# The end of an attention kernel: last unit's values summed key tile by key tile, three low halves moved to VectorE, and a tail on centred weights

## The chip, the cores and the metric

The kernel runs on one core of one Trainium2 chip. The metric is the device time of one execution in microseconds (us). TensorE does matrix products and transposes, VectorE and ScalarE elementwise work and statistics, GpSimd slower elementwise work, and SyncE issues most of the DMAs. The engines run their own instruction streams and meet at semaphores.

## What is computed

`x` has 4 batches of 1024 tokens with 128 features; 16 heads of 64.

```python
x = L0_attn_x
x = x + _layernorm(_L0_attn_ref(_layernorm(x), Wq, Wkv, Wo, bo, rel_emb))
x = x + _layernorm(_L0_ffn_ref(_layernorm(x), w_freq_real, w_freq_imag, bias))

def _L0_attn_ref(x, Wq, Wkv, Wo, bo, rel_emb):      # per batch and head
    dots = einsum('bhid,bhjd->bhij', q, k) * scale + _rel_bias(rel_emb, n)
    out = einsum('bhij,bhjd->bhid', softmax(dots), v)
    return out.reshape(b, n, h * d) @ Wo + bo

def _L0_ffn_ref(x, w_freq_real, w_freq_imag, bias):
    y = real(ifft(einsum('bnd,do->bno', fft(x), w)))
    return y + bias
```

The second part is a product with one 128x128 matrix `M`, which the kernel makes at its start. Both parts are followed by a layer norm (mean taken off, divided by the root of the variance), and their input is a layer norm too.

## The kernel before

A **unit** is one head of one batch, 64 in all, numbered 0 to 63; unit 63 is the last. A unit has 8 tiles of 128 keys or queries, and an index `a` in the lists below is 8 x unit + tile, so 504 to 511 belong to unit 63. Per unit:

- `pe_pass1` and `dve_rowmax` ('1' and 'R'): scores of a query tile, bias added from `toep`, row maximum. `pe_max` and `dve_max` ('m') turn the maxima into a row that a DMA puts beside the queries.
- `pe_pass2`, `dve_near`, `act_exp`, `act_high`, `pool_low` ('2', 'N', 'E', 'H', 'L'), for each key tile: scores minus maximum into one of three 128x1024 places in PSUM (`st0`, `st1`, `pre`), the near bias, the exponential into one of the four buffers of the ring `P32`, its f16 rounding ("high half") into `PP[.., 0, :]` by ScalarE, and the rest ("low half") into `PP[.., 1, :]` by GpSimd. `act_exp(a)` waits until `pool_low(a - 4)` has given its buffer back.
- `pe_values` ('V', lines 702 to 704), for each **query tile**: 8 key tiles with 3 matmuls each (high x high, high x low, low x high), into the bank `pv`; four query tiles share it. The first query tile of a unit waits for the 8 low halves one by one. `dve_values` ('G') divides by the sum of the weights, into `O`, and frees `pv`.

Per pair of heads, `pe_transpose_out` and `act_out` ('t') and `pe_project_out` and `dve_out` ('y') turn `O` and multiply it by the pair's rows of `wos`, through the single bank `aux`, and add the result into `ys`. For batches 0 to 2 the norms and the second part are done as jobs between the units ('s', 'n', 'x', 'z', 'a'). Such a job has a GpSimd part: `pool_add` and `pool_scale`, which refines 1/sqrt by seven small instructions.

The order of each engine is written by hand: a string for one pair of heads per engine (`PE_ORDER` and its like), read once in a period by `turns`, with the index at which each letter begins. GpSimd's reads `POOL_ORDER = 'LLLLLLLLLaLLLLLLL'`: 9 low halves, a job's part, 7 low halves.

For the last batch all is done after the loops, in `pe_tail`, `dve_tail`, `act_tail` and `sp_tail`, in two halves of four tiles (`HALVES = (1, 0)`), and for each half in three rounds k = 0, 1, 2: norm of the attention's output, norm of the first sum, norm of the second part. A round is `dve_stats` (lines 504 to 513), `act_root` (540), `act_scale` (548) and, for k = 0 and 2, `dve_add` (521 and 523). Lines 575 to 582 are the transposes and the products with `M`, with `fb` added by a matmul with the identity.

`dve_first` is VectorE's work before the loops; `sp_first` loads `wos`, `fb` and `bob`. In the first periods the DVE string takes 'm' of unit 1 right before four row maxima.

## Time and profile before

| | |
|---|---|
| median of 3 runs | 1337.95 us (1337.27 to 1338.34) |
| profiled execution | 1336.29 us, of which the span 1334.5 us |
| PE busy | 1266.2 us (95%) |
| DVE, ACT, POOL busy | 1135.6, 1201.0 and 1153.9 us |
| end of the loops, of the last VectorE operation, of the span | about 1284, 1331.7 and 1334.5 us |

The profile calls TensorE PE (its weight loads PEld), VectorE DVE, ScalarE ACT, GpSimd POOL and SyncE SP; a q behind a name is the engine's DMA queue. The busy shares are those of the whole span. Stages that differ lie behind them: the loops to about 1284 us, in which PE hardly pauses, and some 50 us at the end in which it often does.

### The profile page before, as it was taken

The page shows a single profiled execution, that of the slowest core. Times are in us where ns is not written, and L with a number is a line of the kernel's source. Part 1 is how long each engine was busy: PE and PEld are TensorE (multiplying, and loading weights), DVE is VectorE, ACT ScalarE, POOL GpSimd, SP SyncE. Part 2 cuts the span into 40 slices and gives each one's busy share as a digit, 9 for nine tenths or more (in the row PEclk, how much of TensorE's full clock was granted, in tenths as well). Part 3 has the DMA queues.
Part 4 walks back from the last instruction along what each step waited for, and adds up shares of the span by engine and source line. Part 5 has one row for each costly group of instructions (what it writes and reads, how often), then busy time and mean ns, then how long its engine had stood idle before and what let it go on. Part 6 is the DMA issues. An engine that isn't in the chain of part 4 may idle for free.

```text
span 1334.5 us, 42427 instructions
## 1 busy us (share of the span) xinstructions
PE 1266.2 (95%) x17506; PEld 818.8 (61%) x17506; DVE 1135.6 (85%) x2932; ACT 1201.0 (90%) x1492; POOL 1153.9 (86%) x718
## 2 busy tenths in 40 slices
PE   4699999999999999999999999999999999999973
PEld 2256666666666666666666666666666666666663
DVE  6889999988899888898989988988989999888714
ACT  5699999999999999998999999998999999999854
POOL 8499898898889899988998999988899999988970
PEclk9899999999999999999999999999999999999977
DMA  6733222333322233332223433222333422233010
GB/s 184 192 93 87 63 65 64 92 93 93 92 65 79 60 91 92 93 89 68 69 53 93 124 93 92 68 65 54 92 92 93 124 67 68 52 92 92 2 33 16
DMA packets 69793, 109.65 MB, mean 82 GB/s; under 512 B 11008, under 2 KB 33536, under 8 KB 69600
## 3 DMA queue, kind: packets, MB, share of 16 engines
q1 hardware_dynamic: 68960, 106.08, 29.5%
q8 instruction: 138, 2.26, 0.7%
q10 hardware_dynamic: 640, 0.86, 0.3%
q14 instruction: 55, 0.45, 0.1%
HBM read 53.06 MB, written 3.24 MB: 42 GB/s over the span
## 4 chain that ended last, share of the span: by engine, by line
PE 57%; POOL 24%; ACT 10%; issue 5%; DVE 2%; SPq 2%; DMA 1%; POOLq 0%; ACTq 0%; DVEq 0%
POOL PP L862 22%; PE st L687 14%; PE pre L687 7%; PE pv L702 6%; PE pv L704 6%; PE pv L703 6%; PE st L669 4%; PE aux L727 4%; ACT PP L802 4%; PE aux L757 3%; ACT P L785 3%; PE pre L669 2%; ACT ys L838 2%; PE aux L748 2%; PE aux L738 1%
## 5 line engine op out<-in xcount | busy, mean ns | idle before, releaser
L862 POOL TENSOR_TENSOR PP<-P,PP 128x1024 f16<-128x1024 f32 x512 | 1077.8, 2136 | 124.2 <-ACT PP L802 121.1
L802 ACT ACTIVATE PP<-P 128x1024 f16<-128x1024 f32 x512 | 525.3, 1055 | 1.0
L702 PEld LDWEIGHTS pv<-V,PP 128*128 128x128 f16 x4096 | 380.6, 99 | 94.4 <-issue 61.9
L901 DVE CUSTOM_DVE_ANT_0 st<-st,toep 128x1024 f32<-128x1024 f32 x342 | 421.5, 1246 | 12.0 <-issue 10.2
L702 PE MATMUL pv<-V,PP 128*128 128x65 f16 x4096 | 422.5, 194 | 7.1 <-POOL PP L862 5.5
L703 PE MATMUL pv<-V,PP 128*128 128x64 f16 x4096 | 421.3, 194 | 0.0
L704 PE MATMUL pv<-V,PP 128*128 128x65 f16 x4096 | 420.2, 196 | 0.0
L703 PEld LDWEIGHTS pv<-V,PP 128*128 128x128 f16 x4096 | 382.5, 97 | 24.6
L704 PEld LDWEIGHTS pv<-V,PP 128*128 128x128 f16 x4096 | 382.9, 98 | 0.0
L785 ACT ACTIVATE P<-st 128x1024 f32<-128x1024 f32 x341 | 346.4, 1025 | 32.9 <-DVE st L913 21.7
L687 PE MATMUL st<-q,k 128*128 128x512 f16 x1364 | 341.5, 380 | 6.5 <-ACT P L785 4.9
L901 DVE CUSTOM_DVE_ANT_0 pre<-pre,toep 128x1024 f32<-128x1024 f32 x170 | 211.9, 1246 | 5.4 <-issue 4.8
L687 PEld LDWEIGHTS st<-q,k 128*128 128x128 f16 x1364 | 122.0, 98 | 148.2 <-ACT P L785 15.4
L785 ACT ACTIVATE P<-pre 128x1024 f32<-128x1024 f32 x171 | 175.2, 1025 | 14.3 <-DVE pre L913 9.2
L913 DVE TENSOR_TENSOR st<-st,near 128x308 f32<-128x308 f32 (+1 forms) x341 | 160.0, 469 | 32.0 <-PE st L687 28.8
L687 PE MATMUL pre<-q,k 128*128 128x512 f16 x684 | 176.0, 380 | 6.0 <-ACT P L785 4.7
L669 PE MATMUL st<-k,q 64*128 64x512 f16 x684 | 123.7, 389 | 8.9 <-DVE mcol L901 5.0
L940 DVE SCALAR_TENSOR_TENSOR loT<-aux,hiT 128x512 f16<-128x512 f32 x124 | 85.3, 688 | 35.7 <-ACT hiT L809 32.9
L687 PEld LDWEIGHTS pre<-q,k 128*128 128x128 f16 x684 | 61.0, 98 | 77.6 <-ACT P L785 11.0
L913 DVE TENSOR_TENSOR pre<-pre,near 128x308 f32<-128x308 f32 (+1 forms) x171 | 80.2, 469 | 19.4 <-PE pre L687 17.8
L809 ACT ACTIVATE hiT<-aux 128x512 f16<-128x512 f32 x124 | 73.7, 595 | 13.5 <-PE aux L727 12.2
L757 PEld LDWEIGHTS aux<-wos,OT 128*128 128x128 f32 x512 | 64.4, 191 | 16.3 <-ACT OT L823 12.0
(146 smaller groups left out, 1331.2 us busy)
## 6 DMA issues: line engine op xcount, KB each, us to landing
toep<-brow_d SPq DMA_DIRECT2D x64, 480.0 KB, 4.6
q<-hiT SPq DMA_DIRECT2D x128, 128.0 KB, 2.4
k<-hiT SPq DMA_DIRECT2D x124, 128.0 KB, 2.3
near<-erow_d SPq DMA_DIRECT2D x64, 154.0 KB, 4.4
q<-loT SPq DMA_DIRECT2D x64, 128.0 KB, 2.4
k<-loT SPq DMA_DIRECT2D x64, 128.0 KB, 2.4
k<-far_d SPq DMA_DIRECT2D x62, 64.0 KB, 2.0
ys<-L_attn_x SPq DMA_DIRECT2D x7, 512.0 KB, 5.8
```

The costliest lines, as they stand in the source:

```text
L669: last = nc.tensor.matmul(dst[:, 512 * half:512 * half + 512], high[rows, u % 4, 128 * tile:128 * tile + 128], k1[rows, u % 4, 512 * half: ...
L687: last = nc.tensor.matmul(dst[:, 512 * half:512 * half + 512], kk[:, u % 4, 128 * tile:128 * tile + 128], qq[:, u % 4, 512 * half:512 * ha ...
L702: nc.tensor.matmul(acc, PP[:, u % 2, j, 0, part], v[:, DH:2 * DH + 1], start=(j == 0), stop=False)
L703: nc.tensor.matmul(acc[:, 0:DH], PP[:, u % 2, j, 0, part], v[:, 0:DH], start=False, stop=False)
L704: last = nc.tensor.matmul(acc, PP[:, u % 2, j, 1, part], v[:, DH:2 * DH + 1], start=False, stop=(j == NT - 1))
L757: last = nc.tensor.matmul(aux[:, 128 * g:128 * g + 128], OT[:, 128 * g:128 * g + 128], wos[:, s // 2 % PAIRS, :], start=True, stop=True)
L785: nc.scalar.activation(P32[:, a % RING, :], scores(('2', a))[:, :], ACT.Exp).then_inc(exp_done, 1)
L802: nc.scalar.activation(PP[:, u % 2, j, 0, :], P32[:, a % RING, :], ACT.Copy).then_inc(ph_done, 1)
L862: nc.gpsimd.tensor_tensor(PP[:, u % 2, j, 1, :], P32[:, a % RING, :], PP[:, u % 2, j, 0, :], ALU.subtract).then_inc(lo_done, 1)
L901: nc.vector.tensor_tensor_reduce(out=banks[:, :], in0=banks[:, :], in1=toep[:, u % 3, 128 * tile:128 * tile + N], scale=1.0, scalar=-3.0e3 ...
L913: nc.vector.tensor_tensor(banks[:, lo:hi], banks[:, lo:hi], near[:, u % 4, lo - first:hi - first], ALU.add).then_inc(near_done, 1)
L940: nc.vector.scalar_tensor_tensor(out=loT[:, which, part], in0=aux[:, :], scalar=(QSCALE, KSCALE)[which] / WSCALE, in1=hiT[:, which, part], ...
```

## The change

The edits, in the order of the program:

1. `dve_first` takes the mean of each row off the intermediate `at` from which `M` is made (a `tensor_reduce` and a `scalar_tensor_tensor` for one copy).
2. A new `dve_centre` runs on VectorE right behind 'm' of unit 1. It sums the rows of `wos`, `fb`, `bob` and `M` (four `tensor_reduce`) and takes their means off (four `scalar_tensor_tensor`). `pe_project_out` waits for it. With weights centred this way, the outputs that a layer norm follows have mean zero.
3. `pool_low` ends with 508 (`KEPT` = 509). For 509 to 511 `act_exp` writes in place in PSUM, `act_high` reads from there, and the new `dve_low` makes the low half from there.
4. The job's parts of the last slots (`pool_add`, `pool_scale`, `pool_add`, `act_norm`) stand behind the loops; the last load of x now is issued ahead of the store of batch 2.
5. Unit 63's values (`pe_last_values`) go by **key tile** outside and query tile inside, with the first four query tiles summed in `pv` and the other four in `aux`.
6. Two matmuls with the identity put what the earlier heads have summed in `ys` into PSUM, and the last pair's product with `wos` adds to it there; 't' and 'y' of the last pair stand in the tail, each half with its own PSUM.
7. A round's scale is no longer a ScalarE pass: `dve_sums` multiplies and adds in one `scalar_tensor_tensor` for each tile.
8. The transposes take the unscaled first sum `x1`, the product with the centred `M` is scaled behind it, and `fb` is added in that sum, not by matmuls.
9. In two of the six rounds of statistics, ScalarE squares with an accumulated sum (`act_squares`) stand for VectorE's statistics.

```diff
+KEPT = NT * UNITS - 3
 def dve_first(dve):
-            nc.vector.tensor_copy(at, aux[:, 0:2 * D]).then_inc(at_copied, 1)
+            nc.vector.tensor_reduce(lst[:, 1, 52:54], at2, AXIS.X, ALU.add).then_inc(p_dve, 1)
...
+        def dve_centre(dve):
+            dve.wait_ge(wos_in, 16)
+            dve.wait_ge(fb_in, 32)
+            dve.wait_ge(m_copied, 1)
...
+            for a, total in rows:
+                nc.vector.tensor_reduce(total, a, AXIS.X, ALU.add).then_inc(summed, 1)
+            dve.wait_ge(summed, 4)
+            for (a, total), parts in zip(rows, (PAIRS, 1, 1, 1)):
+                nc.vector.scalar_tensor_tensor(out=a, in0=total.unsqueeze(2).to_broadcast([128, parts, D]), scalar=-1.0 / D, in1=a,
+                                               op0=ALU.mult, op1=ALU.add).then_inc(centred, 1)
...
+            def pe_last_values(pe):
+                pe.wait_ge(pv_free, 2 * LAST_U)
+                pe.wait_ge(aux_free, len(AUX))
+                for j in range(NT):
+                    if NT * LAST_U + j < KEPT:
+                        pe.wait_ge(lo_done, NT * LAST_U + j + 1)
+                    else:
+                        pe.wait_ge(low_dve, NT * LAST_U + j - KEPT + 1)
+                    for tile in range(NT):
+                        acc = (pv, aux)[tile // 4][:, (DH + 1) * (tile % 4):(DH + 1) * (tile % 4 + 1)]
...
+                    if j == NT - 3:
+                        for half in HALVES:
+                            nc.tensor.matmul(place('own', half), ident,
+                                             ys[:, last_half(LAST, half), :].rearrange("p g d -> p (g d)"),
+                                             start=True, stop=False, skip_group_check=True)
...
+            def act_squares(act, k, half, count):
...
+                    last = nc.scalar.activation(unused[:, 128 * g:128 * g + 128], src, ACT.Square, scale=D ** -0.5, accum_out=mv[:, at, 1:2]).then_inc(sq_done, 1)
...
+            def dve_low(dve, a):
+                dve.wait_ge(ph_done, a + 1)
+                high = PP[:, LAST_U % 2, a % NT, 0, :]
+                nc.vector.tensor_tensor(PP[:, LAST_U % 2, a % NT, 1, :], scores(('2', a))[:, :], high, ALU.subtract).then_inc(low_dve, 1)
...
+            def dve_sums(dve, k, half, done):
...
+                    last = nc.vector.scalar_tensor_tensor(out=to[:, g, :], in0=src[:, g, :], scalar=rs[:, groups.start + g:groups.start + g + 1],
+                                                          in1=fb[:, :] if k == 1 else add[:, g, :], op0=ALU.mult, op1=ALU.add)
+                last.then_inc(done, 1)
...
+            def dve_tail(dve):
+                for a in range(KEPT, NT * UNITS):
+                    dve_low(dve, a)
+                dve_values(dve, 2 * UNITS - 2)
+                dve.wait_ge(pv_free, 2 * UNITS - 1)
+                dve_values(dve, 2 * UNITS - 1)
+                dve.wait_ge(own_done, 1)
+                dve_spread(dve, 0, 1, 1)
+                dve_scale(dve, 0, 1, 1)
                 dve.wait_ge(fresh_in[LAST], 16)
...
+                dve_sums(dve, 0, 1, x1_ready)
...
+                dve_spread(dve, 1, 1, 2)
+                dve_scale(dve, 0, 0, 2)
+                dve_sums(dve, 0, 0, x1_ready)
...
+                dve_spread(dve, 1, 0, 3)
+                dve_scale(dve, 1, 1, 3)
+                dve.wait_ge(mixed, 1)
+                dve_sums(dve, 1, 1, z_ready)
+                dve_scale(dve, 1, 0, 4)
+                dve.wait_ge(mixed, 2)
+                dve_sums(dve, 1, 0, z_ready)
...
+                dve_spread(dve, 2, 0, 4)
+                dve_scale(dve, 2, 1, 5)
+                dve_sums(dve, 2, 1, o_ready)
+                dve_scale(dve, 2, 0, 6)
+                dve_sums(dve, 2, 0, o_ready)
...
             def act_exp(act, a):
                 act.wait_ge(near_done, a + 1)
+                if a >= KEPT:
+                    nc.scalar.activation(scores(('2', a))[:, :], scores(('2', a))[:, :], ACT.Exp).then_inc(exp_done, 1)
+                    return
```

On GpSimd, the end of its stream, first as it was and then as it is (L862 and L962 are `pool_low`, L873 and L973 `pool_add`, the small ones `pool_scale`):

```order
L862 TENSOR_TENSOR PP<-P32,PP 128x1024 x16
L873 TENSOR_TENSOR ys<-ys 128x512
L880 TENSOR_SCALAR lst<-lst 128x4
L881 TENSOR_TENSOR lst<-lst 128x4
L883 TENSOR_TENSOR lst<-lst 128x4
L885 TENSOR_SCALAR lst<-lst 128x4
L887 TENSOR_TENSOR lst<-lst 128x4
L889 TENSOR_TENSOR lst<-lst 128x4
L891 TENSOR_SCALAR lst<-lst 128x4
L862 TENSOR_TENSOR PP<-P32,PP 128x1024 x7
L873 TENSOR_TENSOR ys<-ys 128x512
```

```order
L962 TENSOR_TENSOR PP<-P32,PP 128x1024 x20
L973 TENSOR_TENSOR ys<-ys 128x512
L980 TENSOR_SCALAR lst<-lst 128x4
L981 TENSOR_TENSOR lst<-lst 128x4
L983 TENSOR_TENSOR lst<-lst 128x4
L985 TENSOR_SCALAR lst<-lst 128x4
L987 TENSOR_TENSOR lst<-lst 128x4
L989 TENSOR_TENSOR lst<-lst 128x4
L991 TENSOR_SCALAR lst<-lst 128x4
L973 TENSOR_TENSOR ys<-ys 128x512
```

The job's part moved from between `pool_low(504)` and `pool_low(505)` to the end, and three low halves are gone.

On VectorE, from the last near biases to the first statistics of the tail, first as it was and then as it is (L921 and L925, now L1022 and L1026, are `dve_values`; L624 is `dve_low`; L967 is `dve_out`):

```order
L913 TENSOR_TENSOR pre<-pre,near 128x308
L913 TENSOR_TENSOR st0<-st0,near 128x218
L921 RECIPROCAL rd<-pv 128x4
L925 TENSOR_TENSOR O<-pv,rd 128x4x64
L921 RECIPROCAL rd<-pv 128x4
L925 TENSOR_TENSOR O<-pv,rd 128x4x64
L921 RECIPROCAL rd<-pv 128x4
L925 TENSOR_TENSOR O<-pv,rd 128x4x64
L967 TENSOR_TENSOR ys<-aux,ys 128x512 x2
L504 BN_STATS stat<-ys 128x6 x4
```

```order
L1013 TENSOR_TENSOR pre<-pre,near 128x308
L1013 TENSOR_TENSOR st0<-st0,near 128x218
L1022 RECIPROCAL rd<-pv 128x4
L1026 TENSOR_TENSOR O<-pv,rd 128x4x64
L624 TENSOR_TENSOR PP<-st1,PP 128x1024
L624 TENSOR_TENSOR PP<-pre,PP 128x1024
L624 TENSOR_TENSOR PP<-st0,PP 128x1024
L1022 RECIPROCAL rd<-pv 128x4
L1026 TENSOR_TENSOR O<-pv,rd 128x4x64
L1022 RECIPROCAL rd<-aux 128x4
L1026 TENSOR_TENSOR O<-aux,rd 128x4x64
L630 BN_STATS stat<-st1 128x6 x4
```

The three low halves stand behind the last division of unit 62, and the two additions into `ys` are gone.

On VectorE near the start, behind 'm' of unit 1 (L932, now L1033), first as it was and then as it is:

```order
L932 TENSOR_SCALAR mrow<-aux 8x128
L899 MEMSET gate 128x1
L901 ISA st0,mcol<-st0,toep 128x1024
L901 ISA mcol 128x1
L899 MEMSET gate 128x1
```

```order
L1033 TENSOR_SCALAR mrow<-aux 8x128
L490 TENSOR_REDUCE lst<-wos 128x8
L490 TENSOR_REDUCE lst<-fb 128x1
L490 TENSOR_REDUCE lst<-bob 128x1
L490 TENSOR_REDUCE lst<-M 128x1
L493 SCALAR_TENSOR_TENSOR wos<-lst,wos 128x1024
L493 SCALAR_TENSOR_TENSOR fb<-lst,fb 128x128
L493 SCALAR_TENSOR_TENSOR bob<-lst,bob 128x128
L493 SCALAR_TENSOR_TENSOR M<-lst,M 128x128
L999 MEMSET gate 128x1
L1001 ISA st0,mcol<-st0,toep 128x1024
```

Eight instructions stand ahead of the four row maxima that follow.

## Rows read from the trace of the kernel before

**Rows 1.** Stretches: us, busy (x) of PE, PEld, DVE, ACT, POOL, clock, DMA share, GB/s.

```profile
60.00:100.00 40.00, 37.34 (x500) 21.50 (x501) 35.28 (x94) 36.79 (x44) 38.61 (x26) 1.00 0.29 77
...
180.00:260.00 80.00, 79.68 (x1112) 51.72 (x1111) 73.00 (x190) 76.77 (x98) 72.53 (x48) 1.00 0.29 77
...
1285.00:1292.10 7.10, 1.51 (x21) 0.94 (x21) 0.00 (x0) 3.26 (x6) 7.10 (x5) 0.69 0.00 1
...
1292.10:1302.10 10.00, 9.26 (x173) 9.10 (x174) 0.61 (x2) 0.00 (x0) 1.17 (x1) 0.54 0.39 107
...
1308.50:1331.70 23.20, 7.50 (x40) 6.94 (x40) 12.83 (x70) 11.71 (x32) 0.00 (x0) 0.71 0.03 10
```

**Rows 2.** GpSimd in order of time: start, length, operation, count [idle before <-releaser].

```profile
1272.06 2.14 POOL L862 TENSOR_TENSOR PP<-P,PP 128x1024 f16<-128x1024 f32 x1 [1.23 <-ACT PP L802]
...
1277.40 14.65 POOL L862 TENSOR_TENSOR PP<-P,PP 128x1024 f16<-128x1024 f32 x7
```

**Rows 3.** The same view for VectorE, last stretch.

```profile
1284.57 0.42 DVE L925 TENSOR_TENSOR O<-pv,rd 128x256 f32<-128x256 f32 x1
...
1308.39 0.86 DVE L504 BATCH_NORM_STATS2 stat<-ys 128x6 f32<-128x128 f32 x4
...
1330.98 0.69 DVE L523 TENSOR_TENSOR ys<-ys 128x512 f32<-128x512 f32 x1 [0.97 <-ACT ys L548]
```

**Rows 4.** The same view for ScalarE, last exponentials and high halves.

```profile
1279.63 1.02 ACT L785 ACTIVATE P<-st 128x1024 f32<-128x1024 f32 x1 [0.23 <-POOL PP L862]
...
1284.73 1.99 ACT L802 ACTIVATE PP<-P 128x1024 f16<-128x1024 f32 x2
```

**Rows 5.** Matmuls into pv alone, by stretch: us, busy (x), clock, DMA share, GB/s.

```profile
1281.20:1284.40 3.20, 3.08 (x96) 1.00 0.02 5
```

**Rows 6.** TensorE in order of time, last stretch.

```profile
1305.28 0.63 PE L748 MATMUL aux<-identity,O 128*128 128x128 f32 x4 [0.88 <-DVE ys L967]
...
1306.59 1.16 PE L757 MATMUL aux<-wos,OT 128*128 128x128 f32 x8 [0.69 <-ACT OT L823]
...
1320.62 1.12 PE L575 MATMUL st<-identity,ys 128*128 128x128 f32 x4 [2.22 <-ACT ys L548]
...
1322.38 0.63 PE L581 MATMUL pre<-M,OT 128*128 128x128 f32 x2
```

**Rows 7.** VectorE by operation and shape: busy us, mean ns of one, idle before.

```profile
L504 DVE BATCH_NORM_STATS2 stat<-ys 128x6 f32<-128x128 f32 x16 | 3.5, 279 | 0.1
...
L511 DVE RECIPROCAL stat<-stat 128x4 f32<-128x4 f32 x6 | 1.1, 178 | 1.8 <-ACT stat L540 1.8
...
L458 DVE SCALAR_TENSOR_TENSOR loT<-st,hiT 128x1024 f16<-128x1024 f32 x2 | 2.4, 1224 | 3.0 <-ACT hiT L405 3.0
...
L446 DVE TENSOR_SCALAR ys<-ys,stat 128x128 f32<-128x128 f32 x8 | 3.5, 751 | 0.0
...
L454 DVE SCALAR_TENSOR_TENSOR wl<-PP,wh 128x896 f16<-128x896 f32 x2 | 2.1, 1088 | 0.1
```

**Rows 8.** The same for ScalarE.

```profile
L540 ACT ACTIVATE stat<-stat 128x4 f32<-128x4 f32 x6 | 1.2, 202 | 7.4 <-DVE stat L509 7.4
...
L548 ACT ACTIVATE ys<-pre,stat 128x128 f32<-128x128 f32 x8 | 3.0, 456 | 0.9 <-DVE stat L513 0.9
```

**Rows 9.** VectorE in order of time, near the start.

```profile
59.78 0.27 DVE L932 TENSOR_SCALAR mrow<-aux 8x128 f16<-8x128 f32 x1
...
60.06 1.23 DVE L901 CUSTOM_DVE_ANT_0 st<-st,toep 128x1024 f32<-128x1024 f32 x1
...
64.76 0.42 DVE L913 TENSOR_TENSOR st<-st,near 128x218 f32<-128x218 f32 x1
```

**Rows 10.** The chain that ended last, near the start: start, length, what.

```profile
65.50 1.65 ACT P L785 x2
...
69.85 2.14 POOL PP L862
```

**Rows 11.** GpSimd in order of time, near the start.

```profile
13.70 12.45 POOL L326 TENSOR_SCALAR PP<-PP 32x1024 f16<-32x1024 f16 x4
```

More of the change, by code:

```diff
@@ L24 @@
 ACT = mybir.ActivationFunctionType
+AXIS = mybir.AxisListType
 f32, f16 = mybir.dt.float32, mybir.dt.float16
@@ L71 @@
 FED = {slot + 2 for slot in JOBS if JOBS[slot][0] in ('x', 1)}
-USED = {'s': set(JOBS), 'n': {slot + d for slot in JOBS for d in (0, 1)}, 'x': FED,
-        'z': {slot for slot in FED if slot >= PAIRS}, 'a': set(JOBS) | {slot + 1 for slot in ADD},
-        'X': set(ENDED.values()), 'O': {slot + PAIRS for slot in ENDED.values()}}
+FINAL = max(JOBS)
+USED = {'s': set(JOBS), 'n': {slot + d for slot in JOBS for d in (0, 1)} - {FINAL + 1}, 'x': FED,
+        'z': {slot for slot in FED if slot >= PAIRS}, 'a': (set(JOBS) | {slot + 1 for slot in ADD}) - {FINAL, FINAL + 1},
+        'X': set(ENDED.values()), 'O': {slot + PAIRS for slot in ENDED.values()} - {FINAL + 2}}
 FRESH, SPARE = (3, 3, 0), (2, 0, 1)
@@ L460, in dve_first @@
             dve.wait_ge(at_done, 1)
-            nc.vector.tensor_copy(at, aux[:, 0:2 * D]).then_inc(at_copied, 1)
+            at2 = aux[:, 0:2 * D].rearrange("p (c n) -> p c n", c=2)
+            nc.vector.tensor_reduce(lst[:, 1, 52:54], at2, AXIS.X, ALU.add).then_inc(p_dve, 1)
+            dve.wait_ge(p_dve, own + 4)
+            nc.vector.scalar_tensor_tensor(out=at.rearrange("p (c n) -> p c n", c=2),
+                                           in0=lst[:, 1, 52:54].unsqueeze(2).to_broadcast([128, 2, D]), scalar=-1.0 / D, in1=at2,
+                                           op0=ALU.mult, op1=ALU.add).then_inc(at_copied, 1)
             dve.wait_ge(high0_done, 3)
@@ L481, in build @@
         HALVES = (1, 0)
-        TURN = {(k, half): 2 * k + place for k in range(3) for place, half in enumerate(HALVES)}
-        xt1 = {1: OT[:, :], 0: Pf[:, 0:512]}
+        ot_half = {1: OT[:, :], 0: Pf[:, 0:512]}
+        xt_half = {1: Pf[:, 512:1024], 0: Pf[:, 1024:1536]}
+        unused = Pf[:, 1536:2048]
         def in_tiles(a):
@@ L537, in act_root @@
-        def act_root(act, k, half):
-            groups = last_half(LAST, half)
-            act.wait_ge(var_ready, TURN[k, half] + 1)
-            nc.scalar.activation(sd[:, groups], rs[:, groups], ACT.Sqrt).then_inc(sd_back, 1)
-        def act_scale(act, k, half):
-            groups = last_half(LAST, half)
-            act.wait_ge(scale_ready, TURN[k, half] + 1)
-            src = (ys[:, groups, :], ys[:, last_half(1, half), :], in_tiles(pre[:, 512 * half:512 * half + 512]))[k]
-            for g in range(4):
-                at = groups.start + g
-                last = nc.scalar.activation(ys[:, at, :], src[:, g, :], ACT.Identity, bias=nm[:, at:at + 1], scale=rs[:, at:at + 1])
-            last.then_inc(tail_norm, 1)
@@ L570, in pe_tail @@
-        def pe_tail(pe):
-            pe.wait_ge(fb_in, 32)
-            for place, half in enumerate(HALVES):
-                pe.wait_ge(tail_norm, TURN[1, half] + 1)
-                for g in range(4):
-                    last = nc.tensor.transpose(st[half][:, 128 * g:128 * g + 128], ys[:, LAST * NT + 4 * half + g, :], ident)
-                last.then_inc(tr1_done, 1)
-            for place, half in enumerate(HALVES):
-                pe.wait_ge(xt1_done, place + 1)
-                for g in range(4):
-                    dst = pre[:, 512 * half + 128 * g:512 * half + 128 * g + 128]
-                    nc.tensor.matmul(dst, xt1[half][:, 128 * g:128 * g + 128], M[:, :], start=True, stop=False)
-                    last = nc.tensor.matmul(dst, ident, fb[:, :], start=False, stop=True)
-                last.then_inc(z_done, 1)
@@ L754, in pe_project_out @@
                 if s == 0:
-                    pe.wait_ge(wos_in, 16)
+                    pe.wait_ge(centred, 4)
                 for g in range(4):
@@ L919, in dve_values @@
                 dve.wait_ge(pv_done, s + 1)
-                g4 = pv[:, 0:4 * (DH + 1)].rearrange("p (g c) -> p g c", g=4)
+                bank = aux if s == 2 * UNITS - 1 else pv
+                g4 = bank[:, 0:4 * (DH + 1)].rearrange("p (g c) -> p g c", g=4)
                 nc.vector.reciprocal(rd[:, :], g4[:, :, DH]).then_inc(rd_done, 1)
@@ L1084, in _ @@
                             pool_scale(pool, index)
+                pool_tail(pool)
             @block.vector
@@ L1097, in _ @@
                         dve_max(dve, index)
+                        if index == 1:
+                            dve_centre(dve)
                     elif what == 'q':
```

201 lines of the change are left out of this document (123 added, 78 removed).

## The prediction, made before the changed kernel ran

> **What bounds the kernel now.** I read the span by stretches first. From 180 to 260 us TensorE is busy 79.68 of 80 us, and VectorE 73.00, ScalarE 76.77 and GpSimd 72.53 [rows 1]; that is the steady part, bound by TensorE, and the change doesn't touch it. At both ends of it TensorE pauses: from 60 to 100 us it is busy 37.34 of 40, from 1285.0 to 1292.1 only 1.51 of 7.1, and from 1308.5 to 1331.7 7.50 of 23.2 [rows 1]. The change works at these ends, so I read them in order of time, engine by engine.
>
> The end is a chain with four links. (a) GpSimd makes low halves back to back, seven in 14.65 us, until 1292.05 [rows 2]; unit 63's values wait for them one by one, since each query tile needs all key tiles. (b) Only then can the other seven query tiles be summed; the matmuls, pausing since 1286, run at a granted clock of 0.54 of full speed and need until 1302.1 [rows 1]. (c) Transpose, product with `wos` and addition pass twice through the one bank `aux`; the first statistics start at 1308.39 [rows 3]. (d) The tail runs until 1331.67, when the last addition (0.69 us from 1330.98) ends [rows 3], and the span ends 2.8 us later with the store.
>
> **Links a and b.** GpSimd does `pool_low(504)` until 1274.20 and starts 505 at 1277.40 [rows 2]: 3.2 us of a job's part lie between, which now stand behind. 505 to 508 take 4 x 2.1 and end at about 1282.6 instead of 1285.8. The exponential of 509 stood behind GpSimd's ring (0.23 us idle, released by `PP`) [rows 4]; in place it doesn't wait, and ScalarE's two remaining pairs end at about 1285.3 instead of 1286.7 (the last two high halves, 1.99 us from 1284.73) [rows 4]. `dve_low` stands behind the division that ends at 1284.99 [rows 3]. Its shape (1024 elements from PSUM with an f16 operand) is not in the trace; nearest is `scalar_tensor_tensor` at 1.22 us [rows 7], which I take, bounds 1.1 and 2.1 (GpSimd's). The three end at 1288.6, or 1291.4 at the upper bound.
>
> TensorE starts on unit 63 at 1285.05 as before (that division frees `pv`), but now with five key tiles ready. At full clock 96 such matmuls take 3.08 us [rows 5], 0.032 each, so 192 take 6.2. The two 512-column identity matmuls in f32 are not in the trace: four of 128 columns take 1.16 with their fill [rows 6], so I take 0.9 each, bounds 0.6 and 2.0. Sum 8.0: end at **1293.0**. The late key tiles 6 and 7 are wanted from 1291.4 on, so `dve_low` is hidden, with near 3 us of cover at the value taken. The clock stays full, since the idle gap ahead is 0.7 us. ScalarE's job part (waiting on GpSimd until about 1285.9, then four scalings of 0.4 and a table load of 1.3) is through by 1288.9 and is not late for the first transposes.
>
> **Link c.** Division 0.6 for the first half, which ends 12 matmuls early (1293.2); transposes 0.63 [rows 6] to 1293.9; copy 0.6 to 1294.5; product 1.16 [rows 6] to 1295.8; the other half is one step behind on every engine and ends at 1296.8. The addition into `ys` is gone. First statistics at **1295.8** instead of 1308.39: 12.6 us earlier.
>
> **Link d, on VectorE unless said.** A set of four 128-column operations takes 0.86 when it is statistics [rows 3], 0.21 each. `dve_sums` reads a scale from memory; the only row with such operands is L446, 3.5 us for 8, 0.44 each [rows 7], and the nearest in operation and width is the statistics. I take 0.9 per set, upper bound 1.75. With 0.42 for aggregation, 0.25 for ScalarE's root (202 ns) [rows 8] and 0.25 for the reciprocal (178 ns) [rows 7]:
> - round 0, first half: statistics to 1297.1, root and reciprocal to 1297.65, sums to 1298.6. Statistics of round 1 to 1299.9. ScalarE has squared the second half by then (four scalings from PSUM are 1.5 us there, 456 ns each with overlap [rows 8]; the accumulated sum is not in the trace; 1.5 to 2.7 us, all but 0.3 hidden). Reciprocal and sums of the second half to 1301.1; its statistics to 1302.4.
> - transposes of the second half on TensorE from 1301.1: idle since 1296.8, it will have lost the full clock, as it had for the same transposes (1.12 us) [rows 6]: to 1302.2. The products with `M` are four at 0.43 apart at the half clock (0.63 us per one, overlapping) [rows 6]: 1304.1 and 1305.9. The ones with `fb` are gone.
> - sums of round 1: 1305.1 and 1306.8 (the second waits for the product); statistics of the second half to 1308.2, ScalarE's squares hidden beside them; reciprocal and sums 1309.3, then 1310.4. The store follows as before, 2.8.
>
> Span without the start: **1313.2**, 21.3 us less. At the full clock through the products, 2 us less; with sums at 0.44 each, six sets on the path, 5 us more.
>
> **The start.** `dve_centre` starts at 60.0 behind L932 [rows 9]; its loads were issued before 39 us, so its waits cost nothing. Two operations of 1024 elements at 1.13 apart (1.22 us alone) [rows 7], six of 128 at 0.2, two waits of 0.1: 3.65 us. The reductions are not in the trace; I take the rate of the others, bounds half and the same again. Queued behind it are four row maxima and the near bias at 64.76 [rows 9]. That bias ends at 65.18, and the exponential at 65.50 waits for it next; both it and GpSimd's low half at 69.85 lie on the chain that ended last [rows 10]. The slack is 0.3, so **3.3 us** are lost, bounds 1.0 and 7. Nothing gives them back: the steady part has no TensorE idle time to shrink. The reduction in `dve_first` adds 0.45 ahead of a wait of 1.9 and costs nothing.
>
> One rule speaks against this place. L454, two operands in SBUF, took 1088 ns [rows 7] from 15.8 us on, while GpSimd ran its own SBUF reads from 13.70 on [rows 11]: nothing in its length shows that one held up the other. The Trainium skill ("SBUF — State Buffer", Who interferes with whom) says that a VectorE instruction with two SBUF inputs contends with a GpSimd instruction that reads SBUF. By that rule the four centring operations would each wait for a low half; the row speaks against it, and the sum goes by the row.
>
> **Sum.** Span 1334.5 - 21.3 + 3.3 = 1316.5, that is 18.0 less. The profiled execution took 1336.29, 1.8 beyond its span, and lies 1.7 below the median of 1337.95; taking the same 18.0 off the median gives **1320.0**. This is how all times below are given.
>
> **Rivals.**
> - The early delay is absorbed. GpSimd pauses 0.66 us before 69.85 and VectorE itself pauses from 66 us on; for it, against it the chain at 65.50. 1337.95 - 21.3 = 1316.7.
> - Centring and low halves exclude each other. Four operations wait for up to one low half (2.1) each: 8.4 more, 1328.4. Against it L454's row [rows 7, 11]; for it the rule above.
> - The clock falls during unit 63's values after all, because TensorE is unevenly fed around 1266 to 1285. 192 matmuls at 0.053 and the identities doubled: 5.6 more, 1325.6. Against it: the clock was 1.0 when 96 values ran just before [rows 5].
> - Slower than before. The place is the steady part: VectorE's delayed stretch leaves it one instruction behind in its fixed order for good, and TensorE waits for it once in each pair of heads. From 60 to 1284 us there are 31 pairs of about 39.5 us. It decides from 18.0 / 31 = 0.58 us each; at 0.75 it is 23.3, 1343. Against it: VectorE idles 7.0 of 80 us in the steady part [rows 1] and catches up.
> - The change doesn't do what it says: unit 63's values still wait for the last low half. That would need `dve_low` beyond 1292, double its upper bound. Then link a and b give back up to 6 us, 1326; the clock loss would be in it.
>
> **How the numbers follow.** Forecast as summed 0.76; absorbed 0.08; centring against low halves 0.05; clock 0.04; low halves late 0.02; slower 0.03; and 0.02 for a set of small mishaps that leaves no change. What a measurement of this kernel can tell from no change is about 0.2%, 2.7 us. So faster 0.95, same 0.02, slower 0.03. The range runs from 1314.5 (2 us clock, 2.3 us of the start, some of a cheaper copy) to 1326.0 (sums at 0.44 each and a second more for accumulations); it takes in the absorbed delay, the clock and the late low halves, and leaves out the centring conflict and the slower case.
>
> **What the profile will show.** If I am right: matmuls into `pv` and `aux` without a gap from 1288.3 to 1296.3 (all after the start is 3.3 us later) at a clock of 1.0; three `dve_low` of about 1.2 us ending near 1292; first statistics near 1299 and the last sums near 1314; at about 68 us the ninth near bias, 3.3 us later than 64.76, and the ninth low half at 73.1 instead of 69.85. I am wrong if the sums take 0.4 us each, if identity matmuls take over 2 us each, if ScalarE's accumulated squares release the roots late, or if the row maxima near 60 us start less than 3 us late.

## The result

| | before | after |
|---|---|---|
| median | 1337.61 us (4 runs, 1335.20 to 1338.34) | 1326.47 us (4 runs, 1324.67 to 1327.68) |
| profiled execution | 1336.29 us | 1326.46 us |
| its span | 1334.5 us | 1324.6 us |

The ratio is 0.9923 with an interval of 0.9908 to 0.9937: the kernel is 11 us faster. The forecast was 1320.0 us with a range up to 1326.0, so the time lies just beyond the range. The sign was right and more than half of the gain came. Nearly all of the rest was lost in one place, near 60 us.

### The profile page after: what moved, and what is told of

It reads as the page before. It is cut to its first block, busy times and chain, and to the rows that moved or that the text cites. A ratio compares the mean times of both kernels' runs of the same rounds, so it can differ in the third digit from the quotient of the medians.

```text
span 1324.6 us, 42390 instructions
## 1 busy us (share of the span) xinstructions
PE 1261.9 (95%) x17494; PEld 813.5 (61%) x17494; DVE 1148.6 (87%) x2934; ACT 1195.0 (90%) x1484; POOL 1149.1 (87%) x715
## 4 chain that ended last, share of the span: by engine, by line
PE 59%; POOL 21%; ACT 10%; issue 5%; DVE 3%; SPq 2%; DMA 1%; DVEq 0%; ACTq 0%; POOLq 0%
POOL PP L962 19%; PE st L783 14%; PE pre L783 7%; PE pv L798 6%; PE pv L800 6%; PE pv L799 6%; PE aux L823 4%; PE st L765 4%; ACT PP L902 4%; PE aux L853 3%; ACT P L884 3%; PE pre L765 2%; ACT ys L938 2%; PE aux L844 2%; PE aux L834 1%
## 5 line engine op out<-in xcount | busy, mean ns | idle before, releaser
L962 POOL TENSOR_TENSOR PP<-P,PP 128x1024 f16<-128x1024 f32 x509 | 1072.6, 2139 | 134.0 <-ACT PP L902 130.8
L798 PEld LDWEIGHTS pv<-V,PP 128*128 128x128 f16 x4032 | 372.8, 99 | 86.6 <-issue 62.1
L798 PE MATMUL pv<-V,PP 128*128 128x65 f16 x4032 | 412.3, 193 | 0.0
L799 PE MATMUL pv<-V,PP 128*128 128x64 f16 x4032 | 411.1, 193 | 0.0
L800 PE MATMUL pv<-V,PP 128*128 128x65 f16 x4032 | 410.0, 195 | 0.0
L799 PEld LDWEIGHTS pv<-V,PP 128*128 128x128 f16 x4032 | 374.5, 97 | 24.6
L800 PEld LDWEIGHTS pv<-V,PP 128*128 128x128 f16 x4032 | 374.9, 97 | 0.0
L1041 DVE SCALAR_TENSOR_TENSOR loT<-aux,hiT 128x512 f16<-128x512 f32 x124 | 85.4, 689 | 35.9 <-ACT hiT L909 32.9
L783 PEld LDWEIGHTS pre<-q,k 128*128 128x128 f16 x684 | 61.5, 98 | 78.0 <-ACT P L884 10.5
L1001 DVE DVE_READ_ACCUMULATOR2_ANT mcol<- 128x1 f32 x512 | 71.6, 140 | 0.0
```

Of the source, the lines that this page charges most:

```text
L783: last = nc.tensor.matmul(dst[:, 512 * half:512 * half + 512], kk[:, u % 4, 128 * tile:128 * tile + 128], qq[:, u % 4, 512 * half:512 * ha ...
L798: nc.tensor.matmul(acc, PP[:, u % 2, j, 0, part], v[:, DH:2 * DH + 1], start=(j == 0), stop=False)
L799: nc.tensor.matmul(acc[:, 0:DH], PP[:, u % 2, j, 0, part], v[:, 0:DH], start=False, stop=False)
L800: last = nc.tensor.matmul(acc, PP[:, u % 2, j, 1, part], v[:, DH:2 * DH + 1], start=False, stop=(j == NT - 1))
L962: nc.gpsimd.tensor_tensor(PP[:, u % 2, j, 1, :], P32[:, a % RING, :], PP[:, u % 2, j, 0, :], ALU.subtract).then_inc(lo_done, 1)
L1001: nc.vector.tensor_tensor_reduce(out=banks[:, :], in0=banks[:, :], in1=toep[:, u % 3, 128 * tile:128 * tile + N], scale=1.0, scalar=-3.0e3 ...
```

## The profile after

By stretches of the kernel after, with columns as in [rows 1]:

```profile
60.00:100.00 40.00, 28.24 (x310) 14.69 (x308) 36.32 (x72) 27.33 (x34) 29.33 (x20) 0.87 0.18 50
180.00:260.00 80.00, 79.66 (x1131) 51.99 (x1130) 72.60 (x193) 76.80 (x98) 72.64 (x48) 1.00 0.32 84
1296.10:1304.20 8.10, 7.94 (x196) 6.77 (x196) 3.79 (x6) 3.13 (x6) 1.90 (x4) 1.00 0.23 67
1304.20:1324.60 20.40, 7.89 (x48) 6.80 (x48) 13.21 (x65) 6.37 (x26) 0.00 (x0) 0.78 0.09 27
```

The steady part is what it was in [rows 1]. Unit 63's values run without a pause at the full clock, in 8 us. But from 60 to 100 us TensorE is busy for 28.24 us instead of 37.34: 9.1 us have gone there. VectorE of the kernel after in order of time, near the start, answers to [rows 9]:

```profile
51.42 0.69 DVE L1041 SCALAR_TENSOR_TENSOR loT<-aux,hiT 128x512 f16<-128x512 f32 x1 [0.79 <-ACT hiT L909]
...
53.76 0.69 DVE L1041 SCALAR_TENSOR_TENSOR loT<-aux,hiT 128x512 f16<-128x512 f32 x1 [0.44 <-ACT hiT L909]
...
60.83 0.27 DVE L1033 TENSOR_SCALAR mrow<-aux 8x128 f16<-8x128 f32 x1
61.02 1.20 DVE L490 TENSOR_REDUCE lst<-wos 128x8 f32<-128x1024 f32 x1
62.15 0.26 DVE L490 TENSOR_REDUCE lst<-fb 128x1 f32<-128x128 f32 x1
...
62.84 2.12 DVE L493 SCALAR_TENSOR_TENSOR wos<-lst,wos 128x1024 f32<-128x1024 f32 x1
64.88 2.21 DVE L493 SCALAR_TENSOR_TENSOR fb<-lst,fb 128x128 f32<-128x128 f32 x1
67.01 2.20 DVE L493 SCALAR_TENSOR_TENSOR bob<-lst,bob 128x128 f32<-128x128 f32 x1
69.13 2.20 DVE L493 SCALAR_TENSOR_TENSOR M<-lst,M 128x128 f32<-128x128 f32 x1
71.27 1.22 DVE L1001 CUSTOM_DVE_ANT_0 st<-st,toep 128x1024 f32<-128x1024 f32 x1
...
75.97 0.42 DVE L1013 TENSOR_TENSOR st<-st,near 128x218 f32<-128x218 f32 x1
```

A subtraction of 128 columns takes as long as one of 1024, and each of the four takes about as long as one low half (2.13 us). `dve_centre` lasts from 61.02 to 71.27, 10.25 us instead of 3.65. The operation alone isn't what is slow: L1041, a `scalar_tensor_tensor` that reads one operand from PSUM and one from SBUF, takes 0.69 us at 51.42, before GpSimd starts at 53.40, and 0.69 at 53.76 beside its first low half. GpSimd in the same stretch, as the count and the minimum, median and maximum length in ns, first its eight low halves of the kernel after, then nine of the kernel before:

```profile
L962 POOL TENSOR_TENSOR PP<-P,PP x8: 2128/2132/3012, 53.4 to 69.0; 128x1024 f16<-128x1024 f32 x8
```

```profile
L862 POOL TENSOR_TENSOR PP<-P,PP x9: 2120/2127/2138, 52.4 to 69.9; 128x1024 f16<-128x1024 f32 x9
```

Seven are as long as ever and one takes 3.01 us: it is the one at 63.93, which began while VectorE's wide subtraction ran. Both engines pay, VectorE by far the more. ScalarE isn't the partner: its last operation before the pause ends at 66.64, and the two subtractions that start after it take 2.20 us like the one before. Its next exponential waited 9.77 us for the near bias:

```profile
76.42 1.02 ACT L884 ACTIVATE P<-st 128x1024 f32<-128x1024 f32 x1 [9.77 <-DVE st L1013]
```

The end, VectorE of the kernel after in order of time, answers to [rows 3] (1331.67 was the end of the last addition there):

```profile
1295.50 0.18 DVE L1022 RECIPROCAL rd<-pv 128x4 f32<-128x4 f32 x1 [2.52 <-PE pv L800]
...
1296.06 1.22 DVE L624 TENSOR_TENSOR PP<-st,PP 128x1024 f16<-128x1024 f32 x1
...
1303.81 0.18 DVE L1022 RECIPROCAL rd<-pv 128x4 f32<-128x4 f32 x1 [4.27 <-PE pv L544]
...
1307.04 0.89 DVE L630 BATCH_NORM_STATS2 stat<-st 128x6 f32<-128x128 f32 x4 [1.92 <-PE st L565]
...
1315.58 1.13 DVE L647 SCALAR_TENSOR_TENSOR ys<-pv,stat,fb 128x128 f32<-128x128 f32 x4 [1.60 <-PE pv L576]
...
1320.64 1.14 DVE L647 SCALAR_TENSOR_TENSOR ys<-ys,stat 128x128 f32<-128x128 f32 x4
```

From the start of unit 62's last division (1284.35 before, 1295.50 after) to the end of the span it is 50.15 us before and 29.1 after. So the tail saved **21.05 us** (21.3 forecast), and it began **11.15 us** later (3.3 forecast). 21.05 - 11.15 = 9.9, the difference of the spans. The wrong term is the one of the start.

## Experiments

Times are medians. The kernel before, run beside each, gave 1335.2 to 1337.3 us. Where only one execution was measured, this is said, and its time can't be told from another by less than the 1 to 3 us that executions of one kernel differ. GpSimd's first eight low halves start at about 53 us and take 16.8 us when nothing holds them. 'm' of unit 1 is the last row ahead of `dve_centre` in the changed kernel.

### What centring costs: left out, and only its sums kept

```diff
 # e1_no_centre
-            for a, total in rows:
-                nc.vector.tensor_reduce(total, a, AXIS.X, ALU.add).then_inc(summed, 1)
-            dve.wait_ge(summed, 4)
-            for (a, total), parts in zip(rows, (PAIRS, 1, 1, 1)):
-                nc.vector.scalar_tensor_tensor(out=a, ...).then_inc(centred, 1)
...
-                    pe.wait_ge(centred, 4)
+                    pe.wait_ge(wos_in, 16)
```

> The eight instructions of dve_centre are left out (so the weights are not centred and the last norms and the output projection lack their mean). Both theories: VectorE's stretch behind 'm' of unit 1 loses its 10.2 us, the ninth near bias comes 10 us earlier, and the time falls by what the place costs. If all of that delay reaches the end: 1326.5 - 9.9 = 1316.6. If part of it is absorbed by the loops, above 1319. Rival (the loss has another place, such as the late return of TensorE's clock near 49 us): above 1323.

Measured: **1316.32 us** (1314.86 to 1317.58), ratio 0.9847 (0.9831 to 0.9864), span 1313.7. Beside 1326.47 that is 10.15 us for a block that was taken to cost 3.3. Both this kernel and the next leave the weights as they are, so they show a time and not the reference's result. `e2_sums_only` drops the four subtractions alone and keeps the four reductions:

> The four tensor_reduce stay, the four scalar_tensor_tensor of dve_centre are left out (weights not centred). They read one operand of SBUF each. Theory (only instructions with two SBUF operands stand against GpSimd's low halves): the four take 1.2 + 3 x 0.2 = 1.8 us and the time is e1's plus 1.5, about 1318. Rival (any VectorE work of this shape is slow there): as long as before, 1.8 us in the profile but with waits on GpSimd around it, above 1320.

Measured in one execution: 1317.51, span 1315.6. The reductions take 1.20 and 3 x 0.26 us here too, and its low halves are all of one length:

```profile
L959 POOL TENSOR_TENSOR PP<-P,PP x9: 2122/2132/2142, 52.4 to 72.0; 128x1024 f16<-128x1024 f32 x9
```

So the reductions run beside GpSimd undisturbed, and nearly all of the price lies in the four subtractions, each of which reads two operands from SBUF (one of them is the sums, spread over the columns).

### Is it the operation or its company? The small ones a second time

```diff
 # e4_small_twice: behind the four subtractions
+            dve.wait_ge(centred, 4)
+            for a, total in rows[1:]:
+                nc.vector.scalar_tensor_tensor(out=a, in0=total.unsqueeze(2).to_broadcast([128, 1, D]), scalar=-1.0 / D, in1=a,
+                                               op0=ALU.mult, op1=ALU.add).then_inc(centred, 1)
```

> As the changed kernel, but the three narrow scalar_tensor_tensor run a second time (the mean, of the sums made before, is taken off twice). GpSimd's eight low halves end at the first of these seven or so and then it has nothing to do, since ScalarE waits for VectorE. Theory (waiting for GpSimd): the added three take 0.2 us apart, +0.7 in all, 1327. Rival (slow by themselves): 2.2 us each, +6.6, 1333.

Measured in one execution: 1329.12, span 1327.2. That is 2.1 us above the theory's 1327. Of the 2.6 us over the changed kernel, 1.9 arose ahead of the edit, since 'm' of unit 1 stands at 62.74 instead of 60.83; the other 0.7 is what was forecast. GpSimd of this kernel ends its eighth low half at 73.11, and VectorE's second round starts behind that:

```profile
55.31 17.80 POOL L966 TENSOR_TENSOR PP<-P,PP 128x1024 f16<-128x1024 f32 x8 [26.35 <-ACT PP L906]
```

```profile
68.93 2.20 DVE L493 SCALAR_TENSOR_TENSOR bob<-lst,bob 128x128 f32<-128x128 f32 x1
...
73.29 0.29 DVE L497 SCALAR_TENSOR_TENSOR fb<-lst,fb 128x128 f32<-128x128 f32 x1
73.50 0.28 DVE L497 SCALAR_TENSOR_TENSOR bob<-lst,bob 128x128 f32<-128x128 f32 x1
```

One instruction on `bob`, one shape, 2.20 us and then 0.28. It is not slow by itself; what differs is GpSimd.

### Elsewhere: before GpSimd starts, and half beside it

```diff
 # e3_early
                     elif what == 'N':
+                        if index == 0:
+                            dve_centre(dve)
                         dve_near(dve, index)
...
                         dve_max(dve, index)
-                        if index == 1:
-                            dve_centre(dve)
```

> dve_centre whole, but ahead of the near bias of index 0 (about 46 us), where GpSimd has no work between 29 and 53 us. Theory (the 2.1 to 2.2 us of each scalar_tensor_tensor are waits for a low half in flight on GpSimd): 1.2 us for the wide one and 0.2 apart for the narrow ones, the block 3.65 us in place of 10.2, of which 1.3 lie in a pause of VectorE: about 1316.6 + 2.4 = 1319. Rival (these instructions are slow by themselves, for their broadcast operand): 2.1 to 2.2 us each again, time 1325 or more.

Measured: **1317.53 us** (1317.00 to 1317.64), ratio 0.9854 (0.9839 to 0.9869), span 1315.8. VectorE of this kernel:

```profile
47.94 1.23 DVE L493 SCALAR_TENSOR_TENSOR wos<-lst,wos 128x1024 f32<-128x1024 f32 x1
49.08 0.29 DVE L493 SCALAR_TENSOR_TENSOR fb<-lst,fb 128x128 f32<-128x128 f32 x1
```

GpSimd stands idle until 55.40. The block lasts 3.6 us, what I had taken for it. By the medians it costs 1.2 us over no centring at all, though the single times of the two kernels overlap (1314.86 to 1317.58 without centring). `e5_split` moves it in four steps ahead of the first four near biases, with the wide subtraction last:

> Centring in four steps ahead of the near biases 0 to 3 (46 to 54 us), where GpSimd has no work and VectorE has pauses of 1.3, 0.65 and 0.6 us: the sum of wos, the three narrow sums, the narrow subtractions, the wide one. Theory: each at its own length, mostly in a pause; 0.5 to 1.5 us lost, about 1317.5. Rival (late near biases delay the exponentials by the full length of the steps): 1320.

Measured: 1319.21 (1318.67 to 1319.73), ratio 0.9868 (0.9853 to 0.9883). The three narrow ones were through in time, but the wide one fell at 54.63, when GpSimd had begun, and the old picture is back (VectorE, then GpSimd's first five low halves, 10.5 us when undisturbed):

```profile
54.63 2.23 DVE L496 SCALAR_TENSOR_TENSOR wos<-lst,wos 128x1024 f32<-128x1024 f32 x1
```

```profile
53.66 11.52 POOL L965 TENSOR_TENSOR PP<-P,PP 128x1024 f16<-128x1024 f32 x5 [24.68 <-ACT PP L905]
```

One such meeting costs VectorE 1.0 and GpSimd 1.0 us. The kernel is 1.7 us slower than `e3_early`; that all of it comes from the meeting wasn't shown, since the other steps stand elsewhere too.

### One operand from SBUF instead of two

```diff
 # e11_one_operand, in the place of the changed kernel
-            for (a, total), parts in zip(rows, (PAIRS, 1, 1, 1)):
-                nc.vector.scalar_tensor_tensor(out=a, ...).then_inc(centred, 1)
+            sums = (lst[:, 0, 52:60], lst[:, 1, 54:57])
+            for total in sums:
+                nc.vector.tensor_scalar(total, total, -1.0 / D, None, ALU.mult).then_inc(summed, 1)
+            dve.wait_ge(summed, 6)
+            for g in range(PAIRS):
+                nc.vector.tensor_scalar(wos[:, g, :], wos[:, g, :], lst[:, 0, 52 + g:53 + g], None, ALU.add).then_inc(centred, 1)
+            for i, a in enumerate((fb, bob, M)):
+                nc.vector.tensor_scalar(a[:, :], a[:, :], lst[:, 1, 54 + i:55 + i], None, ALU.add).then_inc(centred, 1)
```

> As the changed kernel, in the same place beside GpSimd's low halves, but the means are taken off by eleven tensor_scalar of 128 columns, each with one SBUF operand and a scale from memory, in place of four scalar_tensor_tensor. If one operand is what escapes GpSimd: 0.2 us each, 2.5 in all, 1319. If tensor_scalar also stands against GpSimd: the first ones wait for a low half each, at 2.1, until GpSimd has run out of work after four or five of them, then 0.1 to 0.4 each: 1327 to 1328.

Measured in one execution: 1326.82, span 1325.0, no better than the changed kernel and next to the second expectation. VectorE's L497 in order of time, then both L494 and all eight L497 as minimum, median and maximum, then GpSimd's eight low halves in the same form:

```profile
63.28 2.13 DVE L497 TENSOR_SCALAR wos<-wos,lst 128x128 f32<-128x128 f32 x1
...
67.41 2.15 DVE L497 TENSOR_SCALAR wos<-wos,lst 128x128 f32<-128x128 f32 x1
...
69.68 0.67 DVE L497 TENSOR_SCALAR wos<-wos,lst 128x128 f32<-128x128 f32 x3
```

```profile
L494 DVE TENSOR_SCALAR lst<-lst x2: 157/610/1064, 62.1 to 63.1; 128x8 f32<-128x8 f32 x1, 128x3 f32<-128x3 f32 x1
L497 DVE TENSOR_SCALAR wos<-wos,lst x8: 273/274/2159, 63.3 to 70.3; 128x128 f32<-128x128 f32 x8
```

```profile
L967 POOL TENSOR_TENSOR PP<-P,PP x8: 2118/2128/2136, 52.7 to 67.4; 128x1024 f16<-128x1024 f32 x8
```

Three of the additions (63.28, 65.33 and 67.41) waited for a whole low half each, like the subtractions; the five behind them and the last three took 0.27, since GpSimd ended its eighth low half at 52.67 + 16.81 = 69.48. The scale that they read from memory isn't what holds them: the first L494 multiplies 8 columns by a constant and took 1.06 us, from 62.11 to the end of the low half then running (61.01 to 63.15), and the second, of 3 columns, 0.16. So one operand instead of two is no way out in this form. And the price isn't 2.1 us times the instructions: GpSimd is fed by the near biases that stand behind the block in VectorE's queue, so it runs out of work, and the wait with it. With four subtractions or with thirteen small instructions, the block is over soon after GpSimd's eighth low half (71.27 and 71.06 us). The Trainium skill ("SBUF — State Buffer", Who interferes with whom) counts `tensor_scalar` among the operations that can take both ports and so contend, and says that `tensor_reduce` on this chip never does; the traces agree with both (2.15 against 0.27 us; 0.26 us beside GpSimd for a reduction).

### The parts at the end, undone one at a time

```diff
 # e6_all_on_gpsimd: the three last low halves back on GpSimd (the places in PSUM stay)
-KEPT = NT * UNITS - 3
+KEPT = NT * UNITS
```

> As the changed kernel, but GpSimd makes the last three low halves too, through the ring of SBUF buffers. Theory (with key tiles outside and the job's part behind the loops, the low halves are not what the end waits for): the last is ready at 1300.0 where TensorE wants it at 1303; the job's part ends 6 us later and holds ScalarE's table load until 1306.3 where the first copy is wanted at 1305.2: +1.1, 1327.5. Rival (taking them off GpSimd is what brings the gain in link a): +4 or more, 1330.

Measured: 1329.08 (1328.05 to 1331.17), ratio 0.9944 (0.9929 to 0.9959): 2.6 us slower than the changed kernel. The low halves aren't to blame: VectorE divides at 1303.53 as before, so the values had them in time. What is late is GpSimd's next work, and ScalarE behind it (GpSimd's last low halves, then ScalarE and VectorE of this kernel):

```profile
1283.71 16.80 POOL L962 TENSOR_TENSOR PP<-P,PP 128x1024 f16<-128x1024 f32 x8 [1.23 <-ACT PP L902]
...
1303.80 1.65 ACT L938 ACTIVATE ys<-ys,lst 128x128 f32<-128x128 f32 x4 [7.72 <-POOL lst L991]
1305.47 1.28 ACT L601 ACT_TABLE_LOAD   x1
1306.76 0.60 ACT L582 ACTIVATE OT<-pre 128x512 f32<-128x512 f32 x1
...
1309.53 0.89 DVE L630 BATCH_NORM_STATS2 stat<-st 128x6 f32<-128x128 f32 x4 [4.67 <-PE st L565]
```

The copy of the first transposes starts at 1306.76 instead of 1305.20 behind batch 2's norm and a table load, TensorE pauses, its clock is 0.50 from 1308 to 1310, and the statistics start 2.5 us later. With values by key tile, the move of three low halves pays through batch 2's job.

```diff
 # e7_by_query_tile: order of unit 63's values, banks and low halves as changed
-                for j in range(NT):
...
-                    for tile in range(NT):
+                for tile in range(NT):
+                    for j in range(NT):
```

> As the changed kernel, but unit 63's values run by query tile again (still in the two banks, still with three low halves by VectorE). Theory: the first query tile waits for the last low half at 1299.5, the other seven take 5.4 and the identities 1.6: end of the values at 1306.6 in place of 1304.15, +2.5 at the full clock, 1329; if the pause of 3 us loses the clock, up to 1334. Rival (order of the sums is of no matter since TensorE's work is the same): 1326.5.

Measured: 1331.51 (1330.24 to 1332.96, 6 runs), ratio 0.9959 (0.9947 to 0.9972): 5.0 us slower than the changed kernel. TensorE of this kernel by stretches of 2 us, with columns us, busy (x), clock, DMA share and GB/s:

```profile
1296.00:1298.00 2.00, 0.91 (x18) 1.00 0.00 0
1298.00:1300.00 2.00, 0.59 (x11) 0.95 0.00 0
1300.00:1302.00 2.00, 2.00 (x41) 0.50 0.07 21
1302.00:1304.00 2.00, 2.00 (x36) 0.70 0.84 249
```

The first query tile stands until the last low half is there (1299.6), the clock is lost meanwhile, and the other tiles begin at half of it; it is full again from 1304 on. The first four tiles are divided at 1303.70 and the last four at 1308.54, instead of 1303.81 and 1304.48. The order by key tile is what avoids link b. Both undone (`e8_by_query_all_gpsimd`):

> Both undone: by query tile, all low halves on GpSimd (the job's part stays behind the loops). Theory: first query tile ends at 1300.1, the rest needs 7.0: 1307.1 at the full clock, +3 on the values, plus the clock lost in the pause, up to 5 more: 1330 to 1335. Rival (the two add up from e6 and e7 alone): e6's and e7's differences summed.

Measured in one execution: 1330.9, span 1329.1. From the last division of unit 62 to the first statistics it is 16.59 us (1294.53 to 1311.12), against 11.54 in the changed kernel, 14.30 in `e6_all_on_gpsimd` and 15.24 in `e7_by_query_tile`. The two prices, 2.76 and 3.70, would add up to 6.46 and give 5.05: batch 2's job ends late again, but ScalarE is through with its table load at 1305.22, and the values now end so late that the first copy is wanted at 1309.24 only.

### Two further versions, with the last pause of the tail removed

The tail of the changed kernel had one pause of VectorE left, 1.60 us before the sums at 1315.58, for products with `M` at half clock behind the transposes of both halves. `e9_early_and_mix_early` is `e3_early` with the products of the first half ahead of the transposes of the second:

```diff
                 for turn, half in enumerate(HALVES):
                     pe.wait_ge(x1_ready, turn + 1)
...
                     last.then_inc(xt_done, 1)
-                for turn, half in enumerate(HALVES):
                     pe.wait_ge(xt_copied, turn + 1)
```

> e3_early, and TensorE multiplies the first half of x1 with M as soon as its copy is there, ahead of the transposes of the second half (in the changed kernel VectorE pauses 1.6 us there for that product). Theory: the second half's product is the one that ends last and starts right behind its own copy, at 1314.4 instead of 1314.9 on the changed kernel's axis: 0.6 to 1.4 us less than e3, about 1316.5. Rival (the transposes of the second half are now held up by the product): same as e3, 1317.5.

Measured: **1316.74 us** (1315.35 to 1318.06, 4 runs), ratio 0.9860 (0.9845 to 0.9875), span 1313.5. TensorE of this kernel:

```profile
1300.56 0.66 PE L571 MATMUL st<-identity,ys 128*128 128x128 f32 x4 [2.21 <-DVE ys L646]
1301.91 1.16 PE L575 MATMUL pv<-M,PP 128*128 128x128 f32 x8 [0.69 <-ACT PP L585]
1303.11 0.66 PE L571 MATMUL st<-identity,ys 128*128 128x128 f32 x4
1304.45 1.16 PE L575 MATMUL aux<-M,PP 128*128 128x128 f32 x8 [0.69 <-ACT PP L585]
```

All four sets ran at the full clock, and the pause is gone: from the first division of unit 63 to the end of the last sums it is 16.4 us (1294.26 to 1310.66) against 18.0 in the changed kernel (1303.81 to 1321.78) and 18.4 in `e3_early`. By the medians the edit gives 0.8 us beside `e3_early`, and the single times overlap.

`e10_three_steps_and_mix_early` has the same tail and puts the wide subtraction ahead of the first near bias, the three small sums ahead of the second and the small subtractions ahead of the third:

> As e9, but centring in three steps that all end before GpSimd starts: sum and subtraction of wos ahead of near bias 0, three narrow sums ahead of 1, three narrow subtractions ahead of 2. Theory: near bias 0 is 1.0 us late instead of 2.2, each scalar_tensor_tensor at its own length (1.2 and 0.28 us), GpSimd starts about 1 us later than without centring instead of 1.9: 1316. Rival (near biases 1 and 2 take the rest of the delay): as e9.

Measured: **1316.17 us** (1316.12 to 1316.39), ratio 0.9856 (0.9840 to 0.9872), span 1314.3. GpSimd starts at 53.84, and all subtractions are short. The start is no gain of the three steps that could be shown: it is 55.40 in `e3_early` and 54.12 in `e9_early_and_mix_early`, which centre in the same way. Here the second set of products ran at half clock after all (2.08 us), and VectorE waited 1.42 us. The two versions can't be told apart, nor from the kernel without centring (1316.32), which has the tail as changed. Both are some 10 us faster than the changed kernel.

## Why the prediction was wrong

- **The step that failed** is "The start": "Two operations of 1024 elements at 1.13 apart (1.22 us alone) [rows 7], six of 128 at 0.2, two waits of 0.1: 3.65 us". It put the wait for GpSimd at nothing. The reductions are as taken. The four subtractions, in the sum at about 1.1 and 3 x 0.2 us, took 2.1 to 2.2 each, and the block 10.25. The delay of 3.3 us became 10.2 (`e1_no_centre` against the changed kernel), and its upper bound of 7 was too low as well.
- **The evidence that misled** is L454. I read its length, 1088 ns, and concluded that nobody held anybody up. I didn't read the other engine. GpSimd's five L326 in the trace of the kernel before, as minimum, median and maximum:

```profile
L326 POOL TENSOR_SCALAR PP<-PP x5: 2832/2832/3977, 13.7 to 26.1; 32x1024 f16<-32x1024 f16 x5
```

  One of them is 1.1 us too long, and it is the second, from 16.53 on. VectorE's two L454 ran then:

```profile
15.79 2.09 DVE L454 SCALAR_TENSOR_TENSOR wl<-PP,wh 128x896 f16<-128x896 f32 x2
```

  The conflict was there, and GpSimd had paid for it. But it doesn't show in every overlap: the first L454 ran beside the first L326 (13.70 to 16.54) for 0.7 us and neither is long. The row that I had, four in 12.45 us [rows 11], has the same in it: 4 x 2.83 is 11.3.
- **The rival "centring and low halves exclude each other"** was what happened, and had 0.05. It gave 8.4 us more than the sum, 1328.4; on the block it was 6.6 more. It was too high because an instruction that is held is through soon after the low half ends (2.20 us in all, against 0.2 in the sum), and the wide one began in the middle of a low half. The rule of the Trainium skill ("SBUF — State Buffer", Who interferes with whom), that a VectorE instruction with two SBUF inputs contends with a GpSimd instruction that reads SBUF, agrees with `e4_small_twice` (2.20 against 0.28 us). L1041, with one SBUF input, was not held (0.69 us both times). The chance was wrong in a plain way: a rule about two engines was discounted by a row of one. The same section says that the order of issue decides who blocks; that points to GpSimd's row. (The clock rival is mis-added by a little: its own terms, 192 matmuls at 0.053 instead of 0.032 and 1.8 for the identities, give 5.8 and not 5.6. Nothing hangs on it.)
- **The range** left out the conflict by name. A term of unknown cost with a mechanism behind it should have stretched the range to 1328.4 even at a small chance, since nothing else of that size stood in the sum.
- **The remaining 1 us** of the later start isn't from the change. 'm' of unit 1 stood at 59.78 and stands at 60.83, ahead of the block. TensorE by stretches of 2 us, with columns us, busy (x), clock, DMA share and GB/s, first before and then after:

```profile
46.00:48.00 2.00, 1.72 (x8) 1.00 0.60 244
```

```profile
46.00:48.00 2.00, 2.00 (x7) 0.50 0.96 303
```

  The full clock came back a few us later. In `e11_one_operand`, whose program is the same up to there, it was 1.00 in this stretch, so it is no effect of the code ahead. Over the traces of programs that are alike up to there, 'm' of unit 1 stands anywhere from 59.76 (`e8_by_query_all_gpsimd`) to 62.74 us (`e4_small_twice`). That this is the spread of 1 to 3 us between executions of one kernel is likely, but wasn't shown.
- **Links a and b** held: TensorE began on unit 63 right behind the division, values in 8.0 us at the clock of 1.00 (8.0 taken), `dve_low` at 1.22 each (1.22 taken, from a shape of another operation), done at 1299.54, ahead of the key tiles 6 and 7. `e7_by_query_tile` shows that this is owed to the order.
- **Link c** was sized right. From TensorE's first matmul of unit 63 to the first statistics it is 10.84 us (1296.20 to 1307.04) against 10.75 in the sum.
- **Link d** too, 14.74 us from there to the end of the last sums against 14.6, with errors that cancelled, so that the close agreement is partly luck. The sums took 1.13 a set and not 0.9 (0.28 us for one, within the bounds and far from L446's 0.44). The products of the second half with `M` were done 0.6 us sooner than summed, since the full clock came back during them: eight matmuls in 1.26 us behind eight in 1.91. ScalarE's squares, 1.1 us for four, never held up a reciprocal behind them. The clock was gone at the second transposes as forecast (four in 1.11 us), and `e9_early_and_mix_early` shows what that and the order of the products cost together.
- **The rival "absorbed"** gave 1316.7, the time of `e1_no_centre`, by accident: there was no delay to absorb in it. `e3_early` shows that a block of 3.6 us costs 1.2 us in another place. What the whole block would have cost at 60 us without the conflict was not tried, but `e2_sums_only` tells of the slack there: its reductions delay VectorE by 1.8 us, and from 'm' of unit 1 to the ninth low half it is 12.1 us (59.84 to 71.97) against 10.1 in `e1_no_centre` (60.90 to 70.98). Nothing of a delay was absorbed up to there.
- **The steady part** caught up: no price in each pair of heads, 79.66 us busy of 80.

## What to carry to other kernels

Before an instruction is put beside another engine's, look at both engines' rows in an earlier overlap of that kind: the conflict may show only in the length of the one you aren't looking at. Small preparatory work has a price set by where it stands; ahead of the second engine's first instruction these eight cost about 1 us, beside it 10. And where a rule names a conflict, its price belongs in the range, however small the chance given to it.
